# Two Kronecker expert stages: gathers for all 256 pairs at once, block-diagonal and whole-tile products

## The chip, the cores and the metric

The kernel runs on one NeuronCore of a Trainium2 chip. The metric is the device time of one execution in microseconds (us), the median of several runs; all times below are of the kernel before.

## The reference, cut to what matters

Two transformer layers on x of shape (4, 1024, 128). The change touches only the last part of the second layer, a mixture of 64 Kronecker experts that is applied twice. Eight successive rows of the token matrix form one 1024-long token, so there are 512 tokens, held as 256 pairs.

```python
def kmoe(x_flat, W_router, A, B, scale, bias, d_in1, d_in2, d_out1, d_out2, top_k):
    logits = x_flat @ W_router.T
    vals, idx = jax.lax.top_k(logits, top_k)          # top_k = 2 of E = 64
    probs = jax.nn.softmax(vals, axis=-1)
    xs = x_flat.reshape(-1, d_in1, d_in2)
    Ag = A[idx]
    Bg = B[idx]
    Y = jnp.einsum('nkoi,nij,nkpj->nkop', Ag, xs, Bg)
    out = jnp.einsum('nkop,nk->nop', Y, probs).reshape(-1, d_out1 * d_out2)
    return out * scale + bias
```

Up: a 32x32 token becomes 64x64 (A, B of 64x32), then Gelu. Down: 64x64 becomes 32x32 (A, B of 32x64), then a gated residual.

## The kernel before, in words

The program is a chain of stages (`m.stage`), each with a block of code for every engine and a barrier behind it. The last five are `route` ("ru"), `kronecker` (up), `down_logits`, `route` ("rd") and `kronecker` (down). All TensorE code in them is written out without a loop on the chip, so each matmul call is its own instructions.

`route` turns logits into one-hot columns `OHT` (bfloat16) and weighted ones `OHTW`. `Split` makes of each expert table two bfloat16 parts, `TWO` and `LOW`, by casts on ACT (L1626, L1629, L1630), subtractions on DVE (L1635) and on Pool (L1640). In "ru" the turned tokens are loaded into `HD` and copied to `XT`, one half by ACT (L1741), one by Pool (L1686). SP issues all loads of the stage, the small `BDN` ones last, and waits for them.

`kronecker` works in two halves (`sb`) of 128 pairs. In each, `gather` multiplies table parts with one-hot columns, 32 steps of four PSUM quarters of 128 columns: steps of table B go to DVE, which weights them into `BG` (L1899), steps of table A to ACT, which copies them into `AG` (L1958). The destination runs over pairs with a step of 64 elements. Then come four groups (`q`) of 32 pairs. Up: `one_up` (L1819) has four 32x32 tiles a pair, one for each token and expert, ACT copies the result to `HD` (`middle`, L1964), `two_up` (L1830) has two tiles of 64x64, DVE adds scale and bias (`hidden`, L1905) and ACT applies Gelu in place (L1969). Down: `one_down` (L1841) has 64x64 tiles, `two_down` (L1855) 64x32 tiles, two accumulating matmuls for the two experts, DVE gates (L1918) and adds (L1927), SP stores. TensorE runs `one` a group ahead of `two`. Semaphores: `t_out` (middle copied), `y_out` (second result taken).

`W_down` (2 MB) is loaded by SP in the middle of the up stage, when `XT`'s first half is free. `down_logits` loads the down tables (L1621) and the residual x from `x_mid` into `XB` (L2027), splits the tables, and runs 128 matmuls of 256 columns (L2041), whose moving operand is `c.HD[z:z + 64, :, o]`.

Elsewhere, in the first layer, DVE's reduction at L355 reads `PROD` in the order "p h g f" where it lies as "p (h f g)", so with a step of 8 elements; its input there is 512 elements.

## Time and profile before

| | us |
|---|---|
| median of 3 runs | 2060.26 |
| lowest and highest | 2055.48, 2062.05 |
| the profiled execution, its time | 2057.26 |
| its span | 2055.6 |
| TensorE matmuls busy | 1565.4 (76%) |
| DVE busy | 1183.3 (58%) |
| ACT busy | 774.7 (38%) |
| Pool busy | 419.2 (20%) |

The span is from the first to the last instruction of one profiled execution. The granted clock of TensorE is a share of 2.4 GHz: 1.0 or 0.5 at any moment, between them as a mean. A row of the windows view has the stretch and its length, then the busy time (and number of instructions) of TensorE's matmuls, of its weight loads, DVE, ACT and Pool, then the granted clock, the DMA share and GB/s. "issue" as a releaser means that the engine waited for nothing that the profile shows.

### The profile page before, as it was taken

The numbers are of one execution on the slowest core, as the hardware profiler recorded it, in microseconds if no ns is written. First come the engines' busy times: TensorE is split into PE (matmuls) and PEld (weight loads), VectorE is DVE, ScalarE is ACT, GpSimd is POOL, SyncE is SP. The second block draws the span as 40 slices with busy tenths as digits, with TensorE's granted clock in tenths as the row PEclk, the third lists the DMA queues.
The fourth block names the chain that finished last, engine by engine and source line by source line (L and its number), as shares of the span: only waits on it lengthen the run. The fifth ranks groups of instructions, "written<-read, shape, count | busy, mean of one in ns | idle before, by whom it ended". The sixth has DMA issues, their size and how long they took to land. (4 is left out here: it accounts for less than half of the span.)

```text
span 2055.6 us, 43977 instructions
## 1 busy us (share of the span) xinstructions
PE 1565.4 (76%) x16440; PEld 912.8 (44%) x16440; DVE 1183.3 (58%) x2756; ACT 774.7 (38%) x1080; POOL 419.2 (20%) x733
## 2 busy tenths in 40 slices
PE   5656679999999567589989889989566635668775
PEld 3333346666666333123333333333155515665675
DVE  3677645555554588577767767767189643321441
ACT  2111122222222144635545545556433244343431
POOL 1455410000000233312122222221223321001100
PEclk7777789999999899679999999999777758999887
DMA  4000000000000133411112111100121270204011
GB/s 133 0 0 0 0 1 0 0 0 0 0 0 0 53 109 110 107 17 33 18 18 32 18 26 25 23 13 1 59 77 66 63 166 4 45 4 83 3 19 29
DMA packets 90539, 69.69 MB, mean 34 GB/s; under 512 B 49792, under 2 KB 72192, under 8 KB 89728
## 3 DMA queue, kind: packets, MB, share of 16 engines
q1 hardware_dynamic: 89552, 66.75, 13.4%
q8 instruction: 117, 1.92, 0.4%
q10 hardware_dynamic: 816, 0.59, 0.1%
q14 instruction: 54, 0.44, 0.1%
HBM read 43.79 MB, written 23.13 MB: 33 GB/s over the span
## 5 line engine op out<-in xcount | busy, mean ns | idle before, releaser
L1031 DVE TENSOR_REDUCE MP<-PS 128x1 f32<-128x512 f32 (+3 forms) x768 | 395.8, 553 | 175.7 <-PE PS L1177 125.6
L1147 ACT ACTIVATE PT<-PS 128x1024 f32<-128x1024 f32 (+3 forms) x384 | 297.5, 812 | 191.1 <-PE PS L1227 190.5
L1173 PE MATMUL PS<-KS,QS 96*128 96x512 bf16 (+3 forms) x768 | 250.9, 352 | 63.8 <-DVE MP L1031 32.0
L1227 PE MATMUL PS<-QS,KS 99*128 99x512 bf16 (+3 forms) x768 | 194.3, 337 | 16.4 <-issue 8.7
L1173 PEld LDWEIGHTS PS<-KS,QS 96*128 96x128 bf16 x768 | 72.4, 98 | 294.7 <-DVE MP L1031 238.9
L1103 POOL TENSOR_SCALAR_AFFINE_SELECT PT<-PT 128x256 f32<-128x256 f32 x256 | 103.7, 408 | 438.0 <-ACT PT L1147 436.7
L582 DVE TENSOR_TENSOR HH<-PS,SG 128x1024 f32<-128x1024 f32 x72 | 88.2, 1225 | 145.6 <-PE PS L676 134.7
L1202 PE MATMUL PS<-PT,VG 128*32 128x512 f32 (+3 forms) x1536 | 168.3, 511 | 2.4 <-POOL PT L1103 1.8
L630 ACT ACTIVATE SG<-PS 128x1024 f32<-128x1024 f32 x72 | 73.0, 1024 | 253.8 <-PE PS L670 253.7
L659 PEld LDWEIGHTS PS<-WD,HH 128*128 128x128 f32 x1152 | 138.7, 192 | 30.6 <-issue 30.6
L676 PE MATMUL PS<-HT,WU 128*128 128x512 f32 x288 | 136.6, 597 | 11.0 <-DVE HH L582 11.0
L659 PE MATMUL PS<-WD,HH 128*128 128x128 f32 x1152 | 138.9, 275 | 0.0
L670 PE MATMUL PS<-HT,WG 128*128 128x512 f32 x288 | 137.9, 602 | 0.0
L1177 PE MATMUL PS<-LATER,IDENTB 128*128 128x128 bf16 x512 | 114.4, 231 | 0.0
L227 POOL TENSOR_TENSOR VE<-MV,EPS 128x2 f32<-128x2 f32 x80 | 15.7, 197 | 437.7 <-DVE MV L219 437.2
L1958 ACT COPY AG<-PS 128x512 f32<-128x512 f32 x64 | 68.5, 1218 | 65.2 <-PE PS L1788 37.3
L1227 PEld LDWEIGHTS PS<-QS,KS 99*128 99x128 bf16 x768 | 66.6, 100 | 57.0 <-ACT PT L1147 23.0
L676 PEld LDWEIGHTS PS<-HT,WU 128*128 128x128 f32 x288 | 54.5, 191 | 83.2 <-issue 65.9
L574 DVE SCALAR_TENSOR_TENSOR Y<-PS,CW,Y 128x128 f32<-128x128 f32 x256 | 72.1, 344 | 32.7 <-PE PS L659 32.7
L245 PE MATMUL PS<-IDENT,O 128*128 128x128 f32 x96 | 20.4, 321 | 87.1 <-DVE O L365 57.6
L1899 DVE TENSOR_TENSOR BG<-PS,WGT 128x512 f32<-128x512 f32 x64 | 69.0, 1208 | 17.2 <-PE PS L1788 15.5
L245 PE MATMUL PS<-IDENT,XN 128*128 128x128 f32 x96 | 25.3, 388 | 65.9 <-DVE XN L237 65.9
(263 smaller groups left out, 2676.2 us busy)
## 6 DMA issues: line engine op xcount, KB each, us to landing
future_v<-VF SPq DMA_DIRECT2D x8, 1024.0 KB, 4.2
VF<-future_v SPq DMA_DIRECT2D x8, 1024.0 KB
qk_parts<-PARTS SPq DMA_DIRECT2D x24, 256.0 KB, 2.6
QS<-qk_parts SPq DMA_DIRECT2D x96, 64.0 KB
KS<-qk_parts SPq DMA_DIRECT2D x96, 64.0 KB
HD<-ht_mid SPq DMA_DIRECT2D x8, 512.0 KB, 18.8
h<-H SPq DMA_DIRECT2D x8, 256.0 KB, 2.4
H<-h SPq DMA_DIRECT2D x8, 256.0 KB
```

Of the source, the lines that this page charges most:

```text
L582: nc.vector.tensor_tensor(c.HH[:, e % 2, :, :], c.PS[:, 4:6, :], c.SG[:, e % 2, :, :], ALU.mult).then_inc(mul_done, 1)
L630: nc.scalar.activation(c.SG[:, e % 2, :, :], c.PS[:, k:k + 2, :], ACT.Silu).then_inc(silu_done, 1)
L659: last = nc.tensor.matmul(c.PS[:, OUT_BANK[e], b * P:(b + 1) * P], c.HH[:, e % 2, k, b * P:(b + 1) * P], c.WD[:, e, k, :], start=(k == 0), ...
L670: last = nc.tensor.matmul(c.PS[:, 2 * (e % 2) + k, :], c.WG[:, e, k * P:(k + 1) * P], HT, start=True, stop=True)
L676: last = nc.tensor.matmul(c.PS[:, 4 + k, :], c.WU[:, e, k * P:(k + 1) * P], HT, start=True, stop=True)
L1031: nc.vector.reduce_max(c.MP[:, t, half, h:h + 1], c.PS[:, 4 + u % 2, 0:w], X_AXIS).then_inc(max_taken, 1)
L1103: nc.gpsimd.affine_select(out=diagonal, in_=diagonal, compare_op=ALU.is_ge, fill=0.0, base=0, pattern=[[0, 2], [1, P]], channel_multiplier ...
L1147: nc.scalar.activation(c.PT[:, u % 2, p, :, 0:w], c.PS[:, 2 * p:2 * p + 2, 0:w], ACT.Exp).then_inc(exp_done, 1)
L1173: last = nc.tensor.matmul(c.PS[:, 4 + u % 2, 0:w], c.QS[0:KM, slot, h, t * P:(t + 1) * P], c.KS[0:KM, slot, h, 512 * half:512 * half + w], ...
L1177: last = nc.tensor.matmul(c.PS[:, 4 + u % 2, w - P:w], c.IDENTB[:, :], c.LATER[:, :], start=False, stop=True)
L1202: last = nc.tensor.matmul(c.PS[32 * h:32 * h + 32, 6, o:o + w], c.VG[:, g % 2, s, h, :], c.PT[:, u % 2, h // 2, h % 2, 0:w], start=(s == 0 ...
L1227: mm = nc.tensor.matmul(c.PS[:, h, 0:w], c.KS[0:KA, g, h, s * P:(s + 1) * P], c.QS[0:KA, g, h, first:first + w], start=True, stop=True)
```

## The change

The up stage gathers for all 256 pairs at once (256 columns a matmul, 16 steps a table), table B first. The tokens lie block-diagonally in `HD`: each token twice, masked by `MINE`, once for each expert, so the first product is one 64x64 tile for both experts. DVE then applies the routing weights to the product, table A is gathered into the same tile `TB`, and the second product follows. ACT writes Gelu twice, once turned into `HL` for the logits. Products alternate between the two halves of PSUM. `W_down` is loaded at the start of the up stage, the down tables after Pool's masked copies, `x_mid` at the start of the down stage. The down stage keeps its halves; its second product is one 64x64 tile for both experts, of which the diagonal blocks count: ACT copies those of one expert (`halves`), DVE adds the others (`total`), then gates and adds. The copies after gathers write runs of four elements. Cut to its core:

```diff
+def lay_turned(c, sb, e, scale):
+
+    src = c.XR[:, :].rearrange("p (s f n k) -> p s f n k", s=NSB, f=4, k=8)[:, sb, :, :, :].rearrange("p f n k -> p n k f")
+    dst = c.HD[:, sb * SB:(sb + 1) * SB, 32 * e:32 * e + 32].rearrange("p n (k f) -> p n k f", f=4)
+    return scale(dst, src, c.MINE[:, e:e + 1])
...
                 split.subtract_second(pool)
                 pool.wait_ge(xt_loaded[1], 16 * 4)
-                nc.gpsimd.tensor_copy(c.XT[:, 1, :, :].rearrange("p n (k f) -> p f n k", f=4), XL[:, 1, :, :, :])
...
+            if first:
+                dve.wait_ge(mine_set, 1)
+                dve.wait_ge(xt_loaded[0], 16 * 4)
+                lay_turned(c, 0, 1, lambda dst, src, mask: nc.vector.tensor_scalar(dst, src, mask, None, ALU.mult))
...
             if first:
                 split.round_off(act)
+                act.wait_ge(mine_set, 1)
                 act.wait_ge(xt_loaded[0], 16 * 4)
-                nc.scalar.copy(c.XT[:, 0, :, :].rearrange("p n (k f) -> p f n k", f=4), XL[:, 0, :, :, :])
+                lay_turned(c, 0, 0, lambda dst, src, mask: nc.scalar.mul(dst, src, mask))
...
+        for k in range(4):
+            col = n * 4 + k
+            o = c.PS[:, 2 * (n % 4) + k // 2, (k % 2) * PAIRS:(k % 2 + 1) * PAIRS]
+            for part, start in ((c.TWO, True), (c.LOW, False)):
+                for r in range(2):
+                    for e in range(2):
+                        z = 32 * (2 * r + e)
+                        last = nc.tensor.matmul(o[z:z + 32, :], part[:, table, col * 32:col * 32 + 32],
+                                                HOT[:, e, :, r, :], start=start, stop=not start)
+        return last
+
+    def gathered(n):
+
+        return (c.TB[:, :, 4 * n:4 * n + 4],
+                c.PS[:, 2 * (n % 4):2 * (n % 4) + 2, :].rearrange("p b (k n) -> p n (b k)", k=2))
...
+    def product(q):
+
+        for t in range(GROUP):
+            for r in range(2):
+                z, bank, slot = 64 * r, (t + r) % 4, t // 4
+                n = q * GROUP + bank * 8 + slot
+                last = nc.tensor.matmul(c.PS[z:z + 64, 4 * (q % 2) + bank, slot * 64:slot * 64 + 64],
+                                        c.HD[z:z + 64, n, :], c.TB[z:z + 64, n, :], start=True, stop=True)
+        return last
+
+    def produced(q):
+
+        return (c.HD[:, q * GROUP:(q + 1) * GROUP, :],
+                c.PS[:, 4 * (q % 2):4 * (q % 2) + 4, :].rearrange("p k (n o) -> p (k n) o", o=64))
...
+        @block.sync
+        def _(sp):
+            for r in range(2):
+                sp.dma_start(c.WD[64 * r:64 * r + 64, :, :], dram["L1_ffn_W_down"]).then_inc(c.wd_loaded, 16)
+            sp.wait_ge(s["x_laid"], 2)
+            for dst, src in table_loads(rows_down(c), dram, "down"):
+                sp.dma_start(dst, src).then_inc(c.down_loaded, 16)
...
+            for e in range(2):
+                lay_turned(c, 1, e, lambda dst, src, mask: nc.gpsimd.tensor_tensor(
+                    dst, src, bcast(mask.unsqueeze(2).unsqueeze(3), [P, SB, 8, 4]), ALU.mult)
+                    ).then_inc(s["x_laid"], 1)
...
+
+            def take(table, n):
+                dve.wait_ge(s["gath_mm"], table * COLS + n + 1)
+                dst, src = gathered(n)
+                nc.vector.tensor_copy(dst, src).then_inc(s["gath_dve"], 1)
...
+            for q in range(NQ):
+                dve.wait_ge(s["one_mm"], q + 1)
+                dst, src = produced(q)
+                nc.vector.tensor_tensor(dst, src, bcast(c.WGT[:, q * GROUP:(q + 1) * GROUP].unsqueeze(2), [P, GROUP, 64]),
+                                        ALU.mult).then_inc(s["t_out"], 1)
+            for n in range(0, COLS, 2):
+                take(1, n)
+            for q in range(NQ):
+                dve.wait_ge(s["two_mm"], q + 1)
+                dst, src = produced(q)
...
+
+            for n in range(1, COLS, 2):
+                take(0, n)
+            act.wait_ge(s["one_mm"], NQ)
+            for n in range(1, COLS, 2):
+                take(1, n)
+            for q in range(NQ):
+                act.wait_ge(s["y_out"], q + 1)
+                h = c.HD[:, q * GROUP:(q + 1) * GROUP, :]
+                nc.scalar.activation(c.HL[:, q, :, :], h.rearrange("p n o -> p o n"), ACT.Gelu).then_inc(s["hl_out"], 1)
+                act.wait_ge(s["hl_out"], q + 1)
+                nc.scalar.activation(h, h, ACT.Gelu)
+
...
+                for n in range(COLS):
+                    if n >= 4:
+                        pe.wait_ge(s["gath_act"] if n % 2 else s["gath_dve"], table * (COLS // 2) + n // 2 - 1)
+                    elif table:
+                        pe.wait_ge(s["t_out"], NQ - 1 + n // 2)
+                    elif n == 3:
+                        pe.wait_ge(s["w_out"], 1)
+                    gather(1 - table, n).then_inc(s["gath_mm"], 1)
+                pe.wait_ge(s["gath_dve"], (table + 1) * (COLS // 2))
+                pe.wait_ge(s["gath_act"], (table + 1) * (COLS // 2))
+
+            spread_weights().then_inc(s["w_mm"], 1)
+            gathers(0)
+            for q in range(NQ):
+                if q == NQ // NSB:
+                    pe.wait_ge(s["x_laid"], 2)
+                if q >= 2:
+                    pe.wait_ge(s["t_out"], q - 1)
+                product(q).then_inc(s["one_mm"], 1)
+            gathers(1)
+            pe.wait_ge(s["t_out"], NQ)
+            for q in range(NQ):
+                if q >= 2:
+                    pe.wait_ge(s["y_out"], q - 1)
+                product(q).then_inc(s["two_mm"], 1)
...
+    def two(q):
 
         for t in range(GROUP):
             for r in range(2):
                 z, bank, slot = 64 * r, (t + r) % 4, t // 4
                 n = bank * 8 + slot
                 last = nc.tensor.matmul(c.PS[z:z + 64, 4 + bank, slot * 64:slot * 64 + 64],
-                                        c.HD[z:z + 64, q * GROUP + n, :], c.AG[z:z + 64, pair(q) + n, :],
+                                        AG[z:z + 64, pair(q) + n, :], c.HD[z:z + 64, q * GROUP + n, :],
...
+    def blocks(e):
+
+        z, o = 32 * e, 32 * e
+        for r in range(2):
+            for par in range(2):
+                g = 2 * par + r
+                yield (slice(32 * g, 32 * g + 32),
+                       c.PS[64 * r + z:64 * r + z + 32, 4:8, :].rearrange("p k (h n q) -> p k h n q", n=2, q=64)[
+                           :, :, :, par, o:o + 32])
...
-                sp.wait_ge(s["stored"], 16 * NQ)
+            sp.dma_start(c.XB[:, :, :], c.x_mid.rearrange("t d -> (t d)").rearrange("(s p q) -> p s q", p=P, q=32)
+                         ).then_inc(c.x_loaded, 16)
+            OUT = out.rearrange("b t d -> (b t d)").rearrange("(s p q) -> p s q", p=P, q=32)
...
-            def hidden(q):
-                dve.wait_ge(s["two_mm"], q + 1)
-                nc.vector.scalar_tensor_tensor(
...
+            def total(q):
+                dve.wait_ge(s["half_out"], q + 1)
+                if q >= 2:
+                    dve.wait_ge(s["x_done"], q - 1)
+                for (rows, src), n in zip(blocks(0), range(4)):
+                    last = nc.vector.tensor_tensor(
+                        c.TMP[rows, q % 2, :].rearrange("p (k h q) -> p k h q", k=4, h=4), src,
+                        c.HALVED[rows, q % 2, :].rearrange("p (k h q) -> p k h q", k=4, h=4), ALU.add)
+                last.then_inc(s["sum_out"], 1)
 
             def gate(q):
-                b = q // 2
-                dve.wait_ge(s["two_mm"], q + 1)
+                dve.wait_ge(s["sum_out"], q + 1)
                 if q == 0:
                     dve.wait_ge(s["scaled"], 1)
-                if q >= 2:
...
+                nc.vector.tensor_tensor(y, y, bcast(c.SG[:, b:b + 1, :], [P, 16, 32]), ALU.mult
+                                        ).then_inc(s["y_out"], 1)
 
...
+            def halves(q):
+                act.wait_ge(s["two_mm"], q + 1)
+                if q >= 2:
+                    act.wait_ge(s["sum_out"], q - 1)
+                for rows, src in blocks(1):
+                    last = nc.scalar.copy(c.HALVED[rows, q % 2, :].rearrange("p (k h q) -> p k h q", k=4, h=4), src)
+                last.then_inc(s["half_out"], 1)
...
+            def second(q):
                 pe.wait_ge(s["t_out"], q + 1)
                 if q:
-                    pe.wait_ge(s["y_out"], q)
-                (two_up if up else two_down)(q).then_inc(s["two_mm"], 1)
+                    pe.wait_ge(s["sum_out"], q)
+                two(q).then_inc(s["two_mm"], 1)
 
...
+                first(a)
                 for q in range(a, b):
                     if q + 1 < b:
-                        one(q + 1)
-                    two(q)
-
-
-def down_logits(nc, m, c, dram, scratch):
+                        first(q + 1)
+                    second(q)
...
     mm = m.sem("dl_mm")
...
         @block.vector
         def _(dve):
@@ -2038,7 +2150,8 @@
                 y = 64 * (o % 2)
                 for r in range(2):
                     z = 64 * r
-                    last = nc.tensor.matmul(c.PS[y:y + 64, 1 + r, 0:PAIRS], WD[z:z + 64, o, :], c.HD[z:z + 64, :, o],
+                    last = nc.tensor.matmul(c.PS[y:y + 64, 1 + r, 0:PAIRS].rearrange("p (q n) -> p q n", q=NQ),
+                                            c.WD[z:z + 64, o, :], c.HL[z:z + 64, :, o, :],
                                             start=(o < 2), stop=(o >= 62))
```

## Rows read from the trace of the kernel before

**Rows 1.** The windows by stage: up stage, down logits, down stage.
```profile
1704.50:1868.50 164.00, 110.32 (x5144) 101.46 (x5148) 54.99 (x41) 66.70 (x49) 0.00 (x0) 0.93 0.08 17
1868.50:1905.50 37.00, 36.13 (x253) 20.35 (x247) 4.49 (x2) 12.00 (x7) 8.50 (x2) 0.97 0.58 114
1918.30:2055.60 137.30, 99.70 (x4112) 93.77 (x4112) 44.31 (x49) 48.15 (x40) 10.19 (x6) 0.84 0.12 19
```

**Rows 2.** The DMA view, instruction queue: packets, MB; up stage, then down stage.
```profile
q8 instruction: 40, 0.66, 1.7%
...
q8 instruction: 32, 0.52, 1.6%
```

**Rows 3.** The timeline of TensorE in the up stage: start, length (us), records.
```profile
1751.74 2.09 PE L1819 MATMUL PS<-BG,XT 32*32 32x64 f32 x134
1754.92 1.97 PE L1819 MATMUL PS<-BG,XT 32*32 32x64 f32 x122 [1.09 <-issue]
...
1758.82 3.83 PE L1830 MATMUL PS<-AG,HD 64*64 64x64 f32 x123 [1.61 <-issue]
1762.58 2.09 PE L1819 MATMUL PS<-BG,XT 32*32 32x64 f32 x133
```

**Rows 4.** The timeline around W_down's load, all engines.
```profile
1768.01 1.11 SPq L1869 DMA_DIRECT2D XT<-in_L_ffn_W_down  x2
...
1775.99 0.33 PE L1830 MATMUL PS<-AG,HD 64*64 64x64 f32 x4 [2.54 <-DVE HD L1905]
1779.32 6.49 PE L1830 MATMUL PS<-AG,HD 64*64 64x64 f32 x124 [3.00 <-issue]
```

**Rows 5.** The timeline of TensorE in a gather.
```profile
1785.75 0.24 PE L1788 MATMUL PS<-OHT,TWO 128*32 128x128 bf16 x4
1785.81 0.23 PE L1788 MATMUL PS<-OHT,LOW 128*32 128x128 bf16 x4
```

**Rows 6.** Groups by line, last stages: busy us, mean ns, idle before.
```profile
L1899 DVE TENSOR_TENSOR BG<-PS,WGT 128x512 f32<-128x512 f32 x64 | 69.0, 1208 | 17.2 <-PE PS L1788 15.5 <-PE PS L1793 1.6
L1958 ACT COPY AG<-PS 128x512 f32<-128x512 f32 x64 | 68.5, 1218 | 65.2 <-PE PS L1788 37.3 <-PE PS L1793 27.9
...
L1905 DVE SCALAR_TENSOR_TENSOR HD<-PS,SCL,BUP 128x2048 f32<-128x2048 f32 x8 | 18.8, 2350 | 88.4 <-PE PS L1830 88.4
...
L1969 ACT ACTIVATE HD<-HD 128x2048 f32<-128x2048 f32 x8 | 15.3, 1910 | 40.6 <-DVE HD L1905 40.6
...
L1918 DVE TENSOR_TENSOR XT<-PS,GATES 128x512 f32<-128x512 f32 x8 | 5.5, 692 | 84.2 <-PE PS L1855 84.2
```

**Rows 7.** Groups by line, first layer, DVE.
```profile
L355 DVE TENSOR_REDUCE NUM<-PROD 128x128 f32<-128x512 f32 x10 | 10.0, 1046 | 0.0
```

**Rows 8.** The DMA view of the last stages: KB each, median us to landing.
```profile
XT<-in_L_ffn_W_down SPq DMA_DIRECT2D x2, 1024.0 KB, 9.7
...
XT<-x_mid SPq DMA_DIRECT2D x1, 0.1 KB, 18.4
```

**Rows 9.** The timeline of the up route, all engines.
```profile
1679.89 4.21 SPq L1676 DMA_DIRECT2D BDN<-in_L_ffn_bias_down  x4
...
1684.19 1.21 DVE L1732 COPY OHTW<-PS 64x1024 f32<-64x1024 f32 x1
...
1688.62 7.43 ACT L1741 COPY XT<-HD 128x4096 f32<-128x4096 f32 x1
1696.20 7.44 POOL L1686 COPY XT<-HD 128x4096 f32<-128x4096 f32 x1 [5.12 <-DMA HD<-ht_mid]
```

**Rows 10.** SP's waits: us in total, times, longest.
```profile
SPq L1667 <- DMA BDN<-in_L_ffn_bias_down: 13.9, 1, 13.9
```

**Rows 11.** The windows of the down logits, columns as in rows 1.
```profile
1869.30:1870.60 1.30, 1.30 (x13) 0.60 (x9) 0.00 (x0) 0.00 (x0) 0.00 (x0) 0.51 0.87 227
1870.60:1904.70 34.10, 34.03 (x240) 19.44 (x232) 4.49 (x2) 11.41 (x6) 8.50 (x2) 1.00 0.58 111
```

**Rows 12.** The timeline of TensorE, a product in the down stage.
```profile
1955.56 5.50 PE L1841 MATMUL PS<-BG,HD 64*64 64x64 f32 x128
```

285 lines of the change are left out of this document (128 added, 157 removed).

## Prediction

> **What bounds the kernel now.** I read the windows by stage first, because the diff touches only the last five stages: the end of the up route, the up Kronecker stage (164.0 us), the down logits (37.0 us) and the down Kronecker stage (137.3 us) [rows 1]. The reader is to see that TensorE is busy 110.3 of 164.0 us and 99.7 of 137.3 us, that no other engine is near that, and yet that a third of each Kronecker stage is idle on TensorE. The DMA view says what paces it: 40 instruction packets in the up stage, 32 in the down stage [rows 2]. A packet is 16 KB (0.66 MB over 40); the up stage issues 5144 matmuls and as many weight loads, 257 instructions a packet, so one packet is 128 matmul records with their loads. The records are 1024 calls of gather in each of two halves (bfloat16, one record a call) and 8 x 192 calls of float32 products (two records a call).
>
> The timeline of TensorE shows the pace. One group of 32 pairs is `one_up` (128 calls, 256 records, two packets) and `two_up` (64 calls, 128 records, one packet). It starts at 1751.74 and again at 1762.58: 10.84 us for three packets, 3.6 us a packet, while the work in it is 2.09 + 1.97 us for `one_up` and 0.38 + 3.83 us for `two_up` [rows 3]. The pauses, labelled "issue" (1.09, 1.61 us), stand after 128 records of the short kind and not after the long `two_up` packet, which runs straight on into 1762.58. So I read a packet as costing the larger of its own work and about 3.6 us, the time to fetch the next one. 164.0 over 40 is 4.1, 137.3 over 32 is 4.3: the rest is waits and the lower clock.
>
> The Trainium skill (Runtime: NRT & Kernel Launch, section Instruction fetch mechanics) says that crossing a 16 KiB boundary costs one tail-bump that is mostly hidden. The rows speak against it here; by it the product packets of the up stage would cost their own work alone, 8 x 8.3 us, and what it would make of the change is the fourth rival.
>
> **The change part by part.** *Packets.* Up, gathers go from 2048 records of 128 columns to 1024 of 256: 16 packets become 8. The first product goes from two packets a group to one: with the second, 24 packets become 16. So 40 packets become 24. Down, `two_down` (two packets a group) becomes `two` (one): 32 become 24.
>
> *What a packet now costs.* `product` and the new `two` have the shape of `two_up` and `one_down` (64-row, 64-column tiles on 64 columns): 123 records in 3.83 us, so 4.0 us for 128 [rows 3], above the 3.6 of the fetch. At the lower clock (0.5, 1.2 GHz) 124 records take 6.49 us, 6.7 a packet [rows 4]. A gather of 128 columns starts four records every 0.06 us [rows 5]; a packet of 256 columns is then 32 x 0.11 = 3.5 us at full clock, 7 at half.
>
> *Moving PSUM out.* The old copies write single elements 256 bytes apart: 1208 and 1218 ns for 512, where a plain write of 512 takes 692 [rows 6]. The new ones write runs of four and read PSUM with a step of 1 KB. No row has that read. Nearest, `L355` reads SBUF elements 32 bytes apart: 1046 ns for 512 [rows 7], about 1.7 ns an element after a start of 0.15 (both estimates from [rows 6, 7]). Bounds for 1024 elements: 1.2 us (plain) and 2.4 (twice the old copy); I take 2.0, by `L355`. Each engine takes 8 a table: 16 us, against 4 x 3.6 = 14.4 us of packets.
> The Trainium skill (SBUF — State Buffer, section Door 1: The DMA port swizzle) says that SBUF has 16-byte lines and PSUM 8-byte ones, and full rate wants two hits a line. For writes [rows 6] agree; by it the new writes are at full rate and the PSUM reads are not, which is the upper bound again, 19 us a table.
>
> *Up stage, summed.* Start, unchanged, 1 us (estimate). First gathers: I take the clock as 0.5 at the start, after the idle time of the route, so one packet at 7 and three at 3.6, 18 us. `W_down` is now loaded here, and a load delays packets: with the old one issued at 1768.01, TensorE waited 2.54 us (for DVE) and then 3.00 for "issue", where 1.1 to 1.6 is usual [rows 4]; the load lands after 9.7 us [rows 8]. Here that costs 0 to 6; I take 2. Gathers 20, then 2 for the last copies. First products: 8 x 4.0 = 32. DVE's weighting of a group, 2048 elements, is 2.35 by L1905 [rows 6], hidden. Pool lays the second half of x meanwhile, two instructions of 4096 elements; L1686, the same size, takes 7.44 [rows 9]; they are needed at the fifth product, some 40 us in, so they stay hidden up to 20 us each. SP's four A/B down loads are queued behind them and land in this stretch: the same 2 MB, so up to 6 us of late packets; I take 5. Together 37. Second gathers 16.5 (a wait of 0.6 for t_out in it), 2 to drain. Second products: PE 8 x 4.0, but ACT now has two Gelus a group. The plain one is 1.91 [rows 6]. The new one reads h with a step of 256 bytes; bounds 1.91 and 7.4 x 2048/4096 = 3.7 by L1741, a strided write [rows 9]; I take 3.6. ACT then needs 5.6 us a group and is the bound: 4.0 + 2.4 + 8 x 5.6 = 51. The sum is 1 + 20 + 2 + 37 + 18.5 + 51 = 129.5, and 3.5 for a clock of 0.93 as before: 133, so 31 less. At best (plain reads, no late packet) 1 + 17 + 1 + 32 + 16 + 40 = 107; at worst both loads cost 6 (5 more), the copies 2.4 (4 more) and the clock twice its share (4 more): 146.
>
> *Route.* The stage ended with Pool's copy L1686 at 1703.64; it goes. ACT's L1741 stays as a masked copy of the same size, ending at 1696.1; DVE gains one of 4096 elements, 7 us at L355's rate, after its 1685.4, so it ends before. Next late is SP, which waited until about 1698.1 for the small BDN loads [rows 9, 10]. Saved: 5.5 us.
>
> *Down logits.* 256 records take the same time at either clock: 13 in 1.30 us at 0.51, 240 in 34.10 us at 1.00 [rows 11], 0.10 and 0.14 us each. What doesn't follow the clock isn't the array; it is the moving operand, `c.HD[z, :, o]`, with steps of 256 bytes. `HL` makes it contiguous. On four 64x64 tiles a record of 256 columns should cost four times the 64-column one, 4 x 4.0/128 = 0.125 us with two tiles running together as in `two_up`, 0.0625 if all four do. So 16 to 32 us; I take 19, nearer the former, as the gathers run four column tiles together [rows 5]. The split of the tables, whose loads are already there, runs ahead: ACT's six casts are 11.4 us and Pool's last 4 lie behind them [rows 11], so 15 us is the floor. 37.0 becomes 20.5: saved 16.5, bounds 4 and 21.
>
> *Down stage.* x_mid's load (18.4 us in small packets, [rows 8]) moves here from a stage that hid it. Pool's work needs it only before the first add, 40 us later: hidden; packets may come late, 0 to 6. The gathers' copies are 0.7 to 1.05 instead of 1.2 us, sixteen a half against four packets of 3.6: 0 to 4 us less over both halves, I take 2. A group: ACT copies four blocks of 32 partitions x 512 and DVE adds four, at 0.6 (a quarter of L1969's 1.91 and a start, estimate) and 0.69 each; cost goes by elements per partition, so 2.4 and 2.8 us. `second` waits for `sum_out` of the group before: 4.0 + (2.4 + 2.8 + 0.2) = 9.4 us against 3 x 3.6 = 10.8. That is -5 over a half's four groups at full clock; at half clock 6.7 + 6.7 = 13.4, and the clock is 0.84 here [rows 1] (5.50 us for one product, [rows 12]), which gives the 5 back. Behind `second` now stand 6.5 us (halves, total, gate, add) instead of 1.8: DVE comes 4.7 us late to the second half's gathers, and 4.7 at the end. Sum: -2 + 0 + 4.7 + 4.7 = +7, bounds -3 and +14.
>
> **Total:** -5.5 - 31 - 16.5 + 7 = -46. The profiled execution took 2057.3 us (span 2055.6), inside the three runs (2055.5 to 2062.1, median 2060.3), so 2011 us.
>
> **The rivals.** (1) *Clock*: TensorE pauses for `sum_out` and for ACT, and the clock stands at 0.5 more. Each of the 48 packets then costs about 2.7 us more. From my case the gain is gone when 17 more of them run low; at 21 the kernel is at 2068, slower. For it: 0.84 in the down stage. Against: 0.93 in the up stage with a third of it idle, and the new one idles less. (2) *A pause is paid on top of every packet*, some 1.35 us after the 4.0: 32 product packets cost 43 more, 2054. Against: no pause at 1762.58. (3) *Strided reads cost 3 ns an element*, where L355 has 1.7: each ns adds 16 us in the up stage's copies, 16 in its Gelus and 16 in the down stage's copies, so the gain is gone at 2.7 ns, and 3 ns gives 2070, slower. No row has more than 1.8 (L1741), but none reads PSUM so. (4) *Fetches are hidden*, and the pauses belong to something that the change keeps: the 16 packets that the up stage loses bring nothing beyond their work, 16 x 1.3 = 21 us less gain, 2032. (5) *Strided reads are plain*: 107 to 115 us in the up stage, 1989.
>
> **How the numbers follow.** My case 0.66, (5) 0.12, (2) 0.06, (4) 0.06, (1) 0.05, (3) 0.05. My own range is 1994 to 2028; the given one takes in (5) and (4), with their own bounds: 1976 to 2038. A difference within 0.3% (6 us) can't be told from none. (2) falls on that edge. Faster 0.88, same 0.06, slower 0.06, from (1) and (3).
>
> **What would show it.** 24 instruction packets in each Kronecker stage; product packets of 4.0 us without a pause; `L2041`'s successor well under 0.1 us a record; the strided Gelu near 3.6 us and TensorE done before ACT; the up route ending with SP. Wrong if product packets come every 5.3 us, if the granted clock falls below 0.8, or if TensorE stands still for 10 us after a load.

## Result and the profile after

The changed kernel takes 2007.3 us (median of four runs, 2001.0 to 2010.9) against 2060.3 us beside it on the same chip (2055.5 to 2062.1): ratio 0.974, 95% interval 0.971 to 0.978, so 53 us faster. 2011 was predicted. The two profiled executions have spans of 2055.6 and 2007.9 us, 47.7 apart, and the stages ahead of the change ran 1.6 us later in the second one, so 49 us were gained inside the changed stages.

First the windows by stage of the changed kernel: the up stage, the down logits, the down stage, and last the up stage in its four parts (first gathers, first products, second gathers, second products). They answer to [rows 1, 11].

```profile
1700.40:1828.40 128.00, 94.27 (x3088) 90.98 (x3088) 57.06 (x33) 62.00 (x33) 18.66 (x2) 0.89 0.16 36
1828.40:1846.00 17.60, 15.89 (x258) 11.05 (x258) 4.49 (x2) 12.07 (x8) 8.16 (x2) 0.89 0.01 2
...
1858.90:2007.90 149.00, 106.29 (x3088) 104.25 (x3088) 55.72 (x81) 52.12 (x72) 10.18 (x6) 0.85 0.17 31
...
1700.40:1722.90 22.50, 17.56 (x528) 15.39 (x528) 10.22 (x9) 8.11 (x8) 18.66 (x2) 0.88 0.56 122
1722.90:1760.40 37.50, 32.23 (x1024) 32.07 (x1024) 16.05 (x7) 0.00 (x0) 0.00 (x0) 0.91 0.20 44
1760.40:1776.40 16.00, 14.36 (x514) 13.51 (x512) 11.99 (x9) 8.13 (x9) 0.00 (x0) 1.00 0.02 4
1776.40:1828.40 52.00, 30.12 (x1024) 30.02 (x1024) 18.80 (x8) 45.75 (x17) 0.00 (x0) 0.84 0.01 3
```

Counted from the first TensorE record of each stage to that of the next, the end of the up route became 5.5 us shorter (5.5 predicted), the up stage went from 163.2 to 128.2 us (35 less, 31 predicted), the logits from 38.3 to 17.1 (21.2 less, 16.5 predicted), and the down stage from 137.0 to 149.0 (12 more, 7 predicted). The window of the up stage in [rows 1], 164.0 us, ends 0.8 us after the first logits record (1867.69): eight of its 5144 matmuls belong to the logits. In the last row TensorE is busy for 30.12 of 52.00 us and ScalarE for 45.75, so ScalarE now sets the pace there.

The DMA view of the same two Kronecker stages, instruction queue, up and then down. The reader is to see 24 packets in each, where there were 40 and 32 [rows 2].

```profile
q8 instruction: 24, 0.39, 1.3%
...
q8 instruction: 24, 0.39, 1.1%
```

The timeline of TensorE in the up stage's products answers to [rows 3]: both runs of 1024 records, nearly whole.

```profile
1722.97 4.15 PE L1820 MATMUL PS<-TB,HD 64*64 64x64 f32 x134 [1.19 <-ACT TB L1878]
1732.32 13.88 PE L1820 MATMUL PS<-TB,HD 64*64 64x64 f32 x402 [5.20 <-issue]
...
1776.45 30.12 PE L1820 MATMUL PS<-TB,HD 64*64 64x64 f32 x1024 [1.16 <-DVE TB L1852]
```

Without a disturbance eight product packets run back to back, 30.12 / 8 = 3.8 us each. In the first products one pause of 5.20 us stands, beside the loads of the down tables, which SP issued at 1719.21 and 1720.95. The trace's records of the instruction queue show what the pause is. The fetches of the second products start 3.4 to 4.1 us apart; the one before the pause starts at 1719.32 and the next at 1729.64, 10.3 us later, and after W_down's issue at 1700.50 one starts at 1701.57 and the next at 1712.04, 10.5 us later. The groups by line of the up stage, and under them those of the down stage, show the copies [rows 6, 7] and the new Gelu.

```profile
L1888 ACT ACTIVATE TB<-HD 128x2048 f32<-128x2048 f32 x8 | 29.9, 3735 | 5.2 <-DVE HD L1869 5.2
L1852 DVE COPY TB<-PS 128x1024 f32<-128x1024 f32 x16 | 19.6, 1224 | 13.4 <-PE PS L1795 13.4
...
L1878 ACT COPY TB<-PS 128x1024 f32<-128x1024 f32 x16 | 16.2, 1013 | 62.3 <-PE PS L1795 62.3
...
L2027 DVE TENSOR_TENSOR TB<-PS,WGT 128x512 f32<-128x512 f32 x32 | 22.0, 691 | 16.0 <-PE PS L1947 16.0
L2036 DVE TENSOR_TENSOR XR<-PS,XR 32x512 f32<-32x512 f32 x32 | 21.9, 684 | 71.3 <-ACT XR L2087 71.0
L2074 ACT COPY TB<-PS 128x512 f32<-128x512 f32 x32 | 18.7, 587 | 36.9 <-PE PS L1947 36.9
L2087 ACT COPY XR<-PS 32x512 f32<-32x512 f32 x32 | 18.5, 578 | 37.3 <-PE PS L1979 37.0
```

The copies out of PSUM, which now read it with a step of 1 KB in the up stage and of 512 bytes in the down stage, take 1224 and 1013 ns for 1024 elements, 691 and 587 for 512, where the old strided write took 1208 and 1218 for 512. The turned Gelu, which reads SBUF with a step of 256 bytes, takes 3735 ns where the plain one takes 1910. The four small copies and the four small adds of a group (578, 684) cost what the prediction gave them.

The record of the down logits [rows 11]: 256 of them in 15.7 us, 61 ns each, so all four tiles work at once.

```profile
L2153 PE MATMUL PS<-TB,XR 64*64 64x256 f32 x256 | 15.7, 408 | 22.2 <-PEq L72 22.2
```

Last the waits of TensorE in the down stage (us in total, times, longest).

```profile
PE PS L1979 <- DVE XR L2036: 17.1, 6, 5.3
PE PS L1947 <- DVE TB L2027: 5.5, 1, 5.5
PE PS L1947 <- issue: 4.1, 1, 4.1
```

The first two are the second product's price: `second` waits for `sum_out`, and VectorE comes late to the gathers of the second half. The third stands in the first gathers, and the sum had nothing for it.

### The profile page after: what moved, and what is told of

It is laid out like the page before. It is cut to its first block and busy times, and to the rows that moved or that the text cites. A ratio compares the mean times of both kernels' runs of the same rounds, so it can differ in the third digit from the quotient of the medians.

```text
span 2007.9 us, 37887 instructions
## 1 busy us (share of the span) xinstructions
PE 1532.3 (76%) x13368; PEld 902.5 (45%) x13368; DVE 1200.9 (60%) x2789; ACT 773.5 (39%) x1096; POOL 433.6 (22%) x734
## 5 line engine op out<-in xcount | busy, mean ns | idle before, releaser
L227 POOL TENSOR_TENSOR VE<-MV,EPS 128x2 f32<-128x2 f32 x80 | 15.7, 197 | 437.6 <-DVE MV L219 437.1
L1227 PEld LDWEIGHTS PS<-QS,KS 99*128 99x128 bf16 x768 | 66.0, 99 | 56.4 <-ACT PT L1147 22.5
L1820 PE MATMUL PS<-TB,HD 64*64 64x64 f32 x2048 | 62.4, 222 | 7.6 <-issue 5.2
L670 PEld LDWEIGHTS PS<-HT,WG 128*128 128x128 f32 x288 | 50.4, 193 | 38.8 <-issue 38.8
```

The costliest lines, as they stand in the source:

```text
L670: last = nc.tensor.matmul(c.PS[:, 2 * (e % 2) + k, :], c.WG[:, e, k * P:(k + 1) * P], HT, start=True, stop=True)
L1227: mm = nc.tensor.matmul(c.PS[:, h, 0:w], c.KS[0:KA, g, h, s * P:(s + 1) * P], c.QS[0:KA, g, h, first:first + w], start=True, stop=True)
```

## Experiments

Each kernel of the first eight is the changed kernel with one edit (the fourth: the kernel before with one edit); the later ones join edits of these. Ratios are against the kernel before on the same chip, whose medians lay between 2058.3 and 2061.5 us; distances to the changed kernel are taken from the medians, to its 2007.3. It was not run beside them, and its own four runs lie 10 us apart, so distances of 5 to 8 us are not clear of the noise by themselves. The traces, one execution each, leave out the stages ahead: from the first TensorE record of the up route to the end it is 391.0 us before and 341.8 us in the changed kernel, and against that 8.6 less in run 1, 14.3 less in 2, 6.0 more in 3, 20.4 more in 5, 4.6 less in 6, 7.4 less in 7, 11.4 less in 8, 25.8 and 26.4 less in 9 and 10, 36.7 less in 12. Lengths of gathers and products below go from the start of their first record to that of their last.

**1. The down stage's second product as before.** `two` is again `two_down`: both experts summed in PSUM on 32-column tiles, one gate from PSUM, no halves.

```
-            for r in range(2):
-                last = matmul(PS[z:z+64, 4+bank, slot*64:slot*64+64], AG[z:z+64, pair(q)+n, :], HD[z:z+64, q*GROUP+n, :])
+            for e in range(2):  for par in range(2):  for r in range(2):
+                last = matmul(PS[32*g:32*g+32, 4+bank, o:o+32], AG[.., e*32:e*32+32], HD[.., e*32:e*32+32],
+                              start=(e == 0), stop=(e == 1))
-                    total(q); gate(q); add(q)
+                    gate(q);  if q: add(q - 1)
```

> The changed kernel with the second product of the down stage as it was before: two accumulating 64x32 tiles a pair, gated by DVE straight from PSUM, no halves and no total; everything else as changed. Theory 1 (the down stage lost its gain to the chain behind each second product: halves, total, gate, add, 6.5 us at the end of each half, and to a wait for sum_out): the packets go from 24 to 32, a group from 9.3 back to about 10.9 us, yet the second half's gathers get about 4.5 us shorter and the tail 4.5, so the down stage goes from 149 to about 139 us and the kernel to about 1998 us (1994 to 2002). Theory 2 (the down stage lost to x_mid's load, which delays the instruction packets, and to the clock): this edit brings nothing there; with more packets the down stage gets longer, 149 to 155 us, the kernel 2007 to 2013 us.

1999.4 us (1992.8 to 2000.1), ratio 0.970 (0.967 to 0.972), so 8.0 below the changed kernel. Its TensorE timeline in the first half of the down stage shows what comes back in exchange:

```profile
1892.49 2.02 PE L1982 MATMUL PS<-HD,TB 64*32 64x32 f32 x214
1896.98 0.56 PE L1982 MATMUL PS<-HD,TB 64*32 64x32 f32 x42 [2.47 <-issue]
1897.47 5.50 PE L1968 MATMUL PS<-TB,HD 64*64 64x64 f32 x128
```

Two packets a group instead of one, with their pauses, and the low clock in the product between them: that half's products, to the next gather, take 46.8 us, where the changed kernel needs 45.4. So a packet less per group brings 1.4 us in this half and 0.9 in the other, as the price of `sum_out` eats the rest. The gain of this run is outside the groups: the second gathers take 15.9 us instead of 22.5, since VectorE isn't late to them, and from the last product record to the end it is 6.8 us instead of 10.6. Theory 1 holds.

**2. The turned Gelu reads in order.** Same size, same output, plain reads; `HL` then holds its values in the wrong order.

```
-                nc.scalar.activation(c.HL[:, q, :, :], h.rearrange("p n o -> p o n"), ACT.Gelu)
+                nc.scalar.activation(c.HL[:, q, :, :], <the same 2048 elements in order>, ACT.Gelu)
```

> The changed kernel with the first Gelu of each group in the up stage reading its input in the order in which it lies, so the down logits get data in a wrong order; nothing else is changed. Theory 1 (ScalarE sets the pace of the second products of the up stage, because its read with a step of 256 bytes takes 3.74 us and not 1.91): that Gelu takes 1.9 us, a group 3.85 on ScalarE, TensorE with 3.8 becomes the bound, that part goes from 51.6 to about 38 us, the kernel to 1994 us (1991 to 1997). Theory 2 (TensorE and its packets set that part, and ScalarE only ends a little later): 0 to 3 us less.

1992.9 us (1990.8 to 1993.3), ratio 0.967 (0.966 to 0.969). Both Gelus now take 1.9 us, and the part from the first of the second products to the logits goes from 52 to 38 us.

```profile
L1890 ACT ACTIVATE HD<-HD 128x2048 f32<-128x2048 f32 x8 | 15.3, 1911 | 0.3
L1888 ACT ACTIVATE TB<-HD 128x2048 f32<-128x2048 f32 x8 | 15.2, 1898 | 5.4 <-DVE HD L1869 5.4
```

So the reading step alone costs 1.8 us a group, 14.6 us in eight, and all of it was on the path.

**3. No turned copy.** `HL` is gone, the logits read `c.HD[z, :, o]` as before the change.

```
-                nc.scalar.activation(c.HL[:, q, :, :], h.rearrange("p n o -> p o n"), ACT.Gelu)
-                                            c.WD[z:z + 64, o, :], c.HL[z:z + 64, :, o, :],
+                                            c.WD[z:z + 64, o, :], c.HD[z:z + 64, :, o],
```

> The changed kernel without the turned copy HL: one Gelu in place a group, and the down logits read c.HD[z, :, o] with a step of 256 bytes as before the change. Theory 1 (the logits got faster because the moving operand is contiguous): 256 records go from 15.7 us back to about 35, while the second products of the up stage lose the turned Gelu, 51.6 to about 36 us; the sum is +4 us, 2011 us (2007 to 2015). Theory 2 (the logits got faster because their tables and W_down are loaded earlier and no load runs beside them): the logits stay near 16 us and the kernel goes to about 1992 us.

2012.4 us (2008.6 to 2013.3), ratio 0.976 (0.975 to 0.978), 5 above the changed kernel. The two sides of the trade are in its groups by line: the second products part is 36 us instead of 52, and the logits are 36.2 us instead of 15.3, at 144 ns a record (36.9 / 256) as before.

```profile
L2151 PE MATMUL PS<-HD,XR 64*64 64x256 f32 x256 | 36.9, 757 | 5.5 <-PEq L72 5.5
```

By start of stage, of the 21.2 us that the logits gained, ScalarE's turned copy gave back 16.6. The run has its tables and W_down as early as the changed kernel, so theory 2 is out.

**4. Reordered copies alone, in the kernel before.** The gathers' copies write runs of four and read PSUM with the step, and nothing else is changed.

```
-  tensor_tensor(BG[:, :, k:k+4].rearrange("p n k -> p k n"), PS[:, n%4, :].rearrange("p (k n) -> p k n", k=4), ..)
+  tensor_tensor(BG[:, :, k:k+4], PS[:, n%4, :].rearrange("p (k n) -> p n k", k=4), ..)
```

> The kernel of before with one part of the change alone: the copies out of PSUM after each gather step write runs of four elements and read PSUM with a step of 512 bytes. Theory 1 (gathers go at the pace of their instruction packets, 3.6 us for four steps or more): the copies take 0.6 to 0.7 us and not 1.2, the up gathers (27.9 and 28.3 us) lose at most 1 us each, the down ones 1 to 3 each; together 3 to 7 us less, 2055 us. Theory 2 (fetches are hidden, and the copies set the pace of the gathers, 16 of 1.2 us an engine and half): each half's gathers fall by 16 x 0.5 = 8 us, together 32, 2028 us.

2057.6 us (2051.8 to 2062.7, ten runs), ratio 0.999 (0.997 to 1.000). VectorE's copies fell from 1208 to 692 ns and ScalarE's from 1218 to 586 [rows 6], and the gathers of the up stage take 26.8 us each, against 25.7 and 26.3 before: nothing. Their 1024 records wait for packets.

```profile
L1788 PE MATMUL PS<-OHT,LOW 128*32 128x128 bf16 x1024 | 34.2, 231 | 18.0 <-issue 18.0
...
L1899 DVE TENSOR_TENSOR BG<-PS,WGT 128x512 f32<-128x512 f32 x32 | 22.0, 692 | 29.3 <-PE PS L1788 29.2
```

The copies lie behind the packets, and they can't be what the up stage's gathers gained (52 us for both became 34.6); what else changed there is half the records, with twice the columns each.

**5. Products of 32 columns.** The up stage's products take half of the columns.

```
-  matmul(PS[.., slot*64:slot*64+64], HD[z:z+64, n, :], TB[z:z+64, n, :])
+  matmul(PS[.., slot*64:slot*64+32], HD[z:z+64, n, :], TB[z:z+64, n, 0:32])
```

> The changed kernel with both products of the up stage computing only 32 of their 64 columns: as many instructions, about half the work on TensorE; the other columns hold what was there before. Theory 1 (a packet costs the larger of its own work and about 3.6 us for the fetch of the next): the second products' eight packets go from 30.1 to 29 us and no less, with a pause behind each 128 records, and the fetches stay 3.6 us apart; the kernel loses 1 to 3 us. Theory 2 (fetches are hidden, products cost their own work): the eight packets take 17 to 20 us (VectorE's 2.35 us a group is then the bound), the first products fall by 10 us or more, the kernel by as much. Theory 3 (a pause is paid on top of each packet's work): 8 x (2.0 + 1.35) = 27 us.

2029.0 us (one run; its span is 2027.3), 22 *slower* than the changed kernel, with half of the columns. The second products took 30.17 us for 1024 records, just as with 64 columns. The first products took 56.9 us. The timeline of TensorE (first and second products) and then windows of it, whose last but two column is the granted clock:

```profile
1722.21 4.12 PE L1820 MATMUL PS<-TB,HD 64*64 64x32 f32 x134 [1.19 <-ACT TB L1878]
1731.60 47.78 PE L1820 MATMUL PS<-TB,HD 64*64 64x32 f32 x890 [5.27 <-issue]
...
1796.60 30.17 PE L1820 MATMUL PS<-TB,HD 64*64 64x32 f32 x1024 [1.17 <-DVE TB L1852]
```

```profile
1722.00:1730.00 8.00, 4.12 (x134) 4.04 (x134) 2.29 (x1) 0.06 (x1) 0.00 (x0) 0.92 0.84 185
1730.00:1738.00 8.00, 6.40 (x120) 6.40 (x122) 0.00 (x0) 0.00 (x0) 0.00 (x0) 0.50 0.03 6
...
1745.00:1765.00 20.00, 20.00 (x380) 20.00 (x379) 6.87 (x3) 0.00 (x0) 0.00 (x0) 0.50 0.01 2
1765.00:1779.00 14.00, 14.00 (x267) 14.00 (x265) 4.58 (x2) 0.00 (x0) 0.00 (x0) 0.50 0.01 2
```

Theory 1 asked for 29 us and a pause behind each packet, theory 2 for 17 to 20 us, theory 3 for 27. The 30.17 us without a pause fit none of them: theories 2 and 3 are out by the time, and theory 1 has 1 us too little and pauses that are not there. The fetches of these packets start 3.5 to 3.8 us apart, about as in the gathers. After the pause that the loads made, the clock was 0.50 (1.2 GHz) for all 890 records that were left, though TensorE was busy without a gap; a packet then takes 6.9 us. In the changed kernel the same pause is followed by a clock that is back at 1.00 from 1738 on, as its windows show:

```profile
1730.00:1738.00 8.00, 5.68 (x128) 5.68 (x130) 0.00 (x0) 0.00 (x0) 0.00 (x0) 0.58 0.01 3
1738.00:1745.00 7.00, 7.00 (x248) 7.00 (x246) 4.58 (x2) 0.00 (x0) 0.00 (x0) 1.00 0.02 5
```

Nothing in the theories had this, and it became the question of run 11.

**6. Loads of W_down and of the down tables later.** SP issues them after the first group of second products.

```
+            sp.wait_ge(s["two_mm"], 1)
             for r in range(2):
                 sp.dma_start(c.WD[64 * r:64 * r + 64, :, :], dram["L1_ffn_W_down"])
-            sp.wait_ge(s["x_laid"], 2)
```

> The changed kernel with the loads of W_down and of the four down tables issued only when the first group of the second products is done. Theory 1 (a load of 2 MB delays the instruction packets by some 6 us each time, and TensorE stands still for what its own work doesn't cover): the fetch gaps of 10.5 and 10.3 us near 1702 and 1719 go away, the first gathers lose 1 to 4 us and the first products 5 us; the loads now fall where ScalarE is the bound by 13 us, and the fetches that they delay cost nothing; the kernel goes to 2000 us (1997 to 2003). Theory 2 (the late packets come from the start of a stage or from Pool's copies of x, which share the port, and not from the loads): no change within 2 us, or slower if the second products now wait.

2000.2 us (1997.2 to 2007.3), ratio 0.971 (0.967 to 0.974), 7 below. The first gathers take 15.6 us instead of 20.0 and the first products 30.1 instead of 37.3: 11.6 us less. Pool's masked copies and the start of the stage are where they were, so theory 2 is out. The pauses have gone with the loads into the second products, which take 42.2 us instead of 29.9:

```profile
1761.71 11.62 PE L1820 MATMUL PS<-TB,HD 64*64 64x64 f32 x389 [1.16 <-DVE TB L1852]
1778.88 6.20 PE L1820 MATMUL PS<-TB,HD 64*64 64x64 f32 x128 [5.55 <-issue]
1787.82 16.33 PE L1820 MATMUL PS<-TB,HD 64*64 64x64 f32 x507 [2.74 <-issue]
```

ScalarE, the bound there, hides most of it: the part is 57 us instead of 52, and the up stage as a whole 6.7 us shorter.

**7. x_mid's load at the start of the down route.** One line moved.

```
+            else:
+                sp.dma_start(c.XB[:, :, :], c.x_mid...)      # in the down route
-            sp.dma_start(c.XB[:, :, :], c.x_mid...)          # at the start of the down stage
```

> The changed kernel with x_mid's load issued at the start of the route stage ahead of the down stage, 12 us earlier. Theory 1 (this load, 16384 packets of 128 bytes that land after 29 us, delays an instruction packet at 1862 and lets the clock fall, which makes the first gathers of the down stage 24.4 us long against 21.5 before): the pause of 4.1 us at 1871.8 goes away or shrinks, the down stage loses 2 to 5 us, the kernel goes to 2004 us. Theory 2 (the pause has another cause, or the load only delays other packets instead): within 1 us of the changed kernel.

1998.8 us (1994.8 to 2000.7), ratio 0.969 (0.966 to 0.973), 8.5 below. The load is issued at 1841.33 and lands after 12.4 us, before the gathers begin at 1856.1, where the changed kernel issues it at 1858.90, 1.4 us ahead of them. The first gathers of the down stage take 15.3 us instead of 22.1. The route, which now lies beside it, takes 16.6 us instead of 16.2 from the last logits record to the first gather. (The expectation takes the load as 16384 packets of 128 bytes that land after 29 us. The trace of the changed kernel has 4112 packets in that stretch, 2.10 MB, and a landing after 13.1 us; the 29.0 us are Pool's wait for it, most of which lies ahead of the issue.) The timeline of the changed kernel shows what was in them, the pause and then records at the lower clock:

```profile
1871.84 0.32 PE L1947 MATMUL PS<-OHT,LOW 128*64 128x128 bf16 x1 [4.11 <-issue]
```

**8. The turned copy made by VectorE.** ScalarE does one plain Gelu a group, VectorE then copies h turned into `HL`.

```
-                nc.scalar.activation(c.HL[:, q, :, :], h.rearrange("p n o -> p o n"), ACT.Gelu)
+                nc.vector.tensor_copy(c.HL[:, q, :, :], h.rearrange("p n o -> p o n"))   # after the next group's sum
```

> The changed kernel with one Gelu in place a group on ScalarE, and the turned copy HL made from its result by VectorE (a plain copy of 2048 elements, read with a step of 256 bytes). Theory 1 (VectorE reads with a step at its plain rate, as in L1744, 4096 elements in 4.2 us): the copy takes 2.1 to 2.3 us, VectorE 4.5 a group and is the bound instead of ScalarE's 5.65; the second products go from 51.6 to about 44 us, the kernel to about 2000 us. Theory 2 (a step of 256 bytes costs VectorE 1.7 ns an element as L355 does, 3.6 us): VectorE needs 6 us a group, 54 us in all, the kernel 2009 to 2012 us, not faster.

1996.0 us (1994.1 to 1996.3), ratio 0.968 (0.965 to 0.971), 11.4 below; the part is 40 us instead of 52. From its groups by line:

```profile
L1874 DVE SCALAR_TENSOR_TENSOR HD<-PS,SCL,BUP 128x2048 f32<-128x2048 f32 x8 | 18.9, 2364 | 6.2 <-PE PS L1820 6.2
L1857 DVE COPY TB<-HD 128x2048 f32<-128x2048 f32 x8 | 15.9, 1984 | 0.1
```

VectorE makes the same turned read, 2048 elements with a step of 256 bytes, in 1984 ns, which is less than 1 ns an element: the step that doubles ScalarE's time costs VectorE little or nothing.

**9 and 10. The edits together.** Run 9 has all four (1, 6, 7, 8), run 10 leaves out the later loads.

```
run 9:  1 + 6 + 7 + 8
run 10: 1 + 7 + 8
```

> Down stage's second product as before the change, the turned copy made by VectorE, the load of x_mid issued at the start of the route, and the loads of W_down and of the down tables issued after the first group of second products: the four edits of the earlier runs in one kernel. If each gain lies in a part of the stages of its own, they add up: from the changed kernel's 2007.3 us, -8.0 us for the second product, -11.4 for the turned copy, -8.5 for x_mid, and of the 7.2 us (all of it or part) that the later loads brought, only part, as the second products, 42.2 us long with the loads beside them, now end after ScalarE's and VectorE's 40 us: 1973 to 1978 us. Rival: x_mid's load now lands in the gathers in which the other loads no longer lie, and the same pauses of TensorE come back there: 1980 to 1986 us, and the run with the loads left where the change has them is as fast.

> The same without the later loads: second product as before, turned copy by VectorE, x_mid early. If the gains add up: 2007.3 - 8.0 - 11.4 - 8.5 = 1979.4 us, 1977 to 1983; the four together are then 2 to 7 us below it. Rival: VectorE's turned copy or the early load costs what another edit has brought, and the sum is missed by over 4 us: 1984 us or more.

1980.7 us (1976.8 to 1983.4), ratio 0.961 (0.959 to 0.963), and 1980.2 us (1976.8 to 1982.4), ratio 0.961 (0.960 to 0.963). The three add up: 1979.4 was the sum. The fourth brings nothing, and this was missed: I had allowed 2 to 7 us. TensorE's timeline of run 9, second products:

```profile
1764.83 11.57 PE L1823 MATMUL PS<-TB,HD 64*64 64x64 f32 x389 [1.16 <-DVE TB L1855]
1782.77 6.28 PE L1823 MATMUL PS<-TB,HD 64*64 64x64 f32 x128 [6.37 <-issue]
1791.71 16.41 PE L1823 MATMUL PS<-TB,HD 64*64 64x64 f32 x507 [2.66 <-issue]
1816.79 1.54 PE L2136 MATMUL PS<-TB,XR 64*64 64x256 f32 x10 [8.67 <-PEq L72]
```

The stall is that of run 6, but with the turned copy on VectorE nothing longer hides it: the part takes 52.0 us against 40.1 in run 10, and up to it the stage had gained 11.1. The rival of run 9, that x_mid's load would now disturb the gathers, isn't the reason: the first gathers of the down stage take 15.6 and 15.7 us.

**11. Products of 32 columns without the pause.** Runs 5 and 6 in one kernel.

```
run 11: 5 + 6
```

> The up stage's products on 32 of the 64 columns (half of the sums are not computed) as in the earlier run of that kind, but with the loads of W_down and of the down tables after the first group of second products, as in the run of the later loads. There the granted clock fell to 0.5 in the pause that the loads made in the first products and stayed there, 56.9 us for 1024 records. Theory 1: without that pause the clock stays at 1.00, and the first products take 30 us, by their packets of 3.6 to 3.8 us; the low clock then comes with the later loads, in the second products, which go over 45 us. Rival: products of 32 columns after the first gathers are at the low clock with no pause ahead of them as well: 55 us again for the first products.

2012.5 us (one run). The windows of the first products, of the first 5 us of the second ones, and of those once the loads were out:

```profile
1718.00:1748.50 30.50, 30.21 (x1032) 30.20 (x1036) 16.16 (x8) 0.14 (x1) 0.22 (x1) 1.00 0.02 4
...
1764.30:1766.90 2.60, 2.60 (x89) 2.60 (x91) 0.00 (x0) 1.20 (x1) 0.00 (x0) 1.00 0.02 6
1767.00:1769.20 2.20, 2.20 (x48) 2.20 (x46) 0.00 (x0) 0.00 (x0) 0.00 (x0) 0.50 0.00 0
...
1780.00:1820.00 40.00, 37.42 (x693) 37.02 (x691) 11.76 (x5) 30.93 (x12) 0.00 (x0) 0.50 0.25 55
```

Without the pause the first products take 30.05 us at 1.00, so theory 1 holds for them, and they can keep the full clock. The second ones are at the low clock and take 55.4 us, but not for the reason that theory 1 gives: the clock fell 2.6 us after they began at 1764.30, with TensorE busy, while SP issued the loads only at 1769.23 and the first pause, 0.94 us, came at 1783. In run 5 the same second products stayed at 1.00 to their end. The only wait near the fall is that for VectorE ahead of the first record, 1.16 us, and run 5 has it too (1.17). So neither a load nor a missing packet stands ahead of the fall, as in the rival, though in the second products and not in the first. What both runs show is that the narrow products, once at 0.50, stayed there as long as they ran; why the clock falls in one run and not in the other stays open.

**12. Loads after the sixth group.** Run 9 with one number changed.

```
-            sp.wait_ge(s["two_mm"], 1)
+            sp.wait_ge(s["two_mm"], 6)
```

> As the kernel with all four edits, but SP issues the loads of W_down and of the down tables after the sixth of the eight groups of second products instead of after the first. In the runs before, the loads cost TensorE wherever they lay: 5 us of pause and a packet or two at the low clock for each 2 MB, some 11 us out of the first half of the up stage in the one place, 12.5 in the second products in the other, and there the second products became longer than the 40 us of the engines behind them. Theory: what counts is the slack of TensorE where a load lands. Late in the second products TensorE is 9 us ahead of ScalarE and VectorE, and only two of its packets are left, so the stall lies under the others' work: the 11 us come free in the first half, and at most 5 are lost where the casts of the logits wait for the tables: 1980.7 - 4 to - 10, that is 1971 to 1977 us. Rival: the tables land after the last Gelu and the casts wait for them, and the logits' packets come late too, so all is given back: 1978 to 1984 us.

1970.8 us (1966.7 to 1973.6), ratio 0.957 (0.955 to 0.958), 36 below the changed kernel and the fastest of all. Issued at 1788.60, the loads find TensorE with one packet to run, which is there already:

```profile
1765.88 26.64 PE L1823 MATMUL PS<-TB,HD 64*64 64x64 f32 x896 [1.16 <-DVE TB L1855]
1792.74 3.95 PE L1823 MATMUL PS<-TB,HD 64*64 64x64 f32 x128 [0.22 <-DVE HD L1877]
1805.99 1.55 PE L2136 MATMUL PS<-TB,XR 64*64 64x256 f32 x10 [9.29 <-PEq L72]
```

No pause of TensorE's in the products, so less was lost than the theory had allowed. The fetches were late here too (they start 9.6 and 10.6 us after the one before), but no record was waiting for them. The casts of the tables do wait, 7.56 us for B_down on ScalarE, but the logits' records don't need them, and from the first of them to the gathers of the down stage it is 34.5 us, against 33.1 in run 9.

## Why the prediction was right, and where it was not

The total came out 3.7 us from the median, and part of that is luck: the up stage and the logits gained 4 and 4.7 us more than forecast, the down stage lost 5 us more, and these cancel in part.

**The pace by packets** holds. 24 packets in each stage, as forecast; product packets of 3.8 us back to back (4.0 forecast), no pause on top, so rival (2) is out. Run 4 shows it for the gathers: with copies of 0.69 and 0.59 us instead of 1.2 they don't move. Rival (4), fetches hidden, is out too: the gathers of the up stage, the same columns in 8 packets fewer, gained 17 us (52 to 34.6), and the fetches of the gathers before start 3.4 to 3.8 us apart with 2.2 us of work in each packet. The Trainium skill (Runtime: NRT & Kernel Launch, section Instruction fetch mechanics) has a crossing of 16 KiB mostly hidden; the rows of run 4, 18.0 us of waits for "issue" in 2048 records, go against it where a packet holds less work than 3.4 us. What stays open is which of two close limits sets a product packet: with half of the columns it takes the same 3.8 us (run 5), so it isn't the columns, but what is left of its own work (6.9 us at half clock, so some 3.4 at full clock, an estimate) and the fetch lie within 0.4 us of each other. The forecast's reason for 4.0, own work above the fetch, is therefore not shown.

**Copies out of PSUM** were taken at 2.0 us for 1024 elements, with plain rate (1.2) as the lower bound; they took 1.22 and 1.01. Choosing by `L355` failed: it reads SBUF with a step, and PSUM with a step of 1 KB cost nothing here. In run 8 VectorE reads SBUF with a step at less than 1 ns an element too, so the 1.7 ns of `L355` may be the reduction's and not the step's; no run separates them. Rival (5), strided reads plain, so came true for PSUM, and not for ScalarE's Gelu (3.7 us); rival (3) is out. The Trainium skill (SBUF — State Buffer, section Door 1: The DMA port swizzle) gives SBUF 16-byte lines and PSUM 8-byte ones, and wants two hits on an SBUF line for full rate. Of the reads with a step of 256 bytes, ScalarE's (3735 against 1910 ns) agrees and VectorE's (1984) does not, and the reads of PSUM (1224, 1013 ns) show no penalty. The second gathers so took 14.6 us, not 16.5.

**Up stage, 128 us where 133 were forecast.** The 3.5 us for the clock weren't needed: it is 1.00 in the second gathers and products, and low after 1811.7, when TensorE has nothing to do. 2 us are the copies. The loads were underrated, and a packet's own time overrated, and by luck the two cancelled. Run 6 gives their sizes: first gathers 15.6 us without W_down's load and 20.0 with it (4.4, taken as 2; 3.6 against run 9, where the clock rises as late as in the changed kernel), first products 30.1 without the tables' loads and 37.3 with (7.2, taken as 5 and bounded by 6), against 32 taken for the packets alone. The second products, 51 forecast with ScalarE as the bound at 3.6 + 1.9 us a group, took 52, and runs 2 and 8 (38 and 40 us), which lighten ScalarE, show that it was the bound.

**Route**: 5.5 forecast, 5.5 measured, with SP as the one that ends it, as forecast.

**Down logits**: 61 ns a record, all four tiles at once. I took 19 us, between 16 and 32, for what measured 15.7. The split of the tables, the floor of 15 us, ends on Pool at 1843.1, 1.4 us before the last record.

**Down stage, the step that missed.** What failed is "hidden" for x_mid's load, at 0 of 0 to 6: it lands after 13.1 us in small packets, TensorE waits 4.11 us for its next instructions meanwhile and then runs at the lower clock. The first gathers (from the stage's first record to the first product) took 24.4 us against 21.5 before, 3 more, where the copies should have made them 1 shorter: 4 of the 5 us that were missed. In run 7 they take 18.0. The load was hidden from its consumer, and not from the engine whose instructions are fetched beside it.

The two prices of the second product came as forecast: the second gathers, to the next product, took 23.4 us against 18.8 (4.6 more; 4.7 less 1 for the copies forecast), and from the last product record to the end it is 10.6 us against 6.8 (3.8 more; 4.7 forecast). The zero for the products came out (45.4 against 44.6 us in the first half, 45.2 against 45.4 in the other) by another sum than the forecast's. It had every one of a half's four groups at 9.4 us against 10.8, and the clock giving the 5 us back. From one second product to the next it is 9.3 us in the changed kernel, as forecast, against 11.1 and 10.6 before, but before the third step was only 6.8 us, since no first product lies in it, and now it is 9.3, for the wait for `sum_out` is 5.34 us there. The first two steps gain 3.2 us, the third loses 2.5.

```profile
1913.09 3.95 PE L1979 MATMUL PS<-HD,TB 64*64 64x64 f32 x128 [1.61 <-DVE XR L2036]
1922.38 6.38 PE L1979 MATMUL PS<-HD,TB 64*64 64x64 f32 x128 [5.34 <-DVE XR L2036]
```

The low clock is in it (5.50 and 6.38 us for two of the eight packets), but it was in the half before as well (5.50 us for a product, [rows 12]), and what it adds to the first half is one product at 5.50 instead of 3.95 us ahead of the first `second`. So it gave back 1.5 us and not 5.

**Rival (1), the clock,** didn't come in the changed kernel (0.89 and 0.85 in the two stages, 0.93 and 0.84 before). Runs 5 and 11 show how much it can cost, 48 and 53 us of products at half clock, but with 32 columns; products of 64 columns were back at 1.00 after about one packet.

## What to carry to other kernels

Count the instruction packets of a stage that issues many small matmuls, and compare each one's own work with the fetch: where a packet holds less work than the fetch takes (2.2 us against 3.6 in the gathers), half the records for the same columns save time. While a bulk load of 2 MB landed, TensorE's next instructions came late, so put it where TensorE has slack and little left to fetch (run 12 against run 9, 10 us for one number), not where its data are merely not needed yet. When one engine makes a second, turned copy for another, price the strided read by engine: it was 1.8 us a group dearer on ScalarE and almost free on VectorE.

## What the runs showed of the hardware beyond that

- A step in the read costs by engine and memory: ScalarE from SBUF with 256 bytes 3735 ns for 2048 against 1910 in order; VectorE the same read 1984; either from PSUM with 1 KB 1013 and 1224 for 1024; TensorE's moving operand with 256 bytes 144 ns a record of 256 columns against 61 (run 3).
- Halving the columns of a 64x64 product from 64 to 32 saved nothing at full clock (30.17 and 30.12 us for 1024 records) and made the kernel 22 us slower in run 5, since the clock stayed at 0.50 with TensorE busy without a gap, where the 64-column products, resumed at 1732.32 after the same pause, had it back by 1738. In run 11 the narrow products fell to 0.50 with no pause or load ahead, 2.6 us after they began.
- While a load of 2 MB lands, the next fetch of instructions starts 9.0 to 10.5 us after the one before instead of 3.4 to 4.1 (changed kernel and runs 5, 6 and 9), and TensorE stands still for what its own work doesn't cover, 2.7 to 6.4 us. W_down's and the tables' loads together cost 11 to 12.5 us of TensorE's time in whichever half of the stage they fall (runs 6 and 9), and 1.4 us, in the logits and the route, where no product waits for a fetch (34.5 against 33.1 us, run 12).
